# Routed layers of a graph network: experts ranked from the logits, softmax weights after the row numbers, a second product split around the turned rows

**Profile.** The page is one execution under the profiler, slowest core; times in us unless marked ns, Lnnn a source line. Parts: engine busy times, 40 slices in busy tenths (PEclk is TensorE's granted clock), DMA queues, the critical chain, the costliest instruction groups (busy, mean ns, idle before and its releaser), DMA issues.

```text
span 927.9 us, 15512 instructions
## 1 busy us (share of the span) xinstructions
PE 860.1 (93%) x5657; PEld 691.2 (74%) x5657; DVE 436.2 (47%) x1410; ACT 282.4 (30%) x629; POOL 178.7 (19%) x181
## 2 busy tenths in 40 slices
PE   6999998899999999899987779999999999999896
PEld 4786656799999877688966668787787755666765
DVE  7889655522222331642357986522436143440623
ACT  4221552222222114233336983333211112115210
POOL 3001000222221200035425873000100300000230
PEclk9999999999999999999997999999999999999999
DMA  8403002398995603249542000254200100312695
GB/s 296 166 2 96 1 1 56 103 332 318 325 329 213 237 1 137 56 137 314 181 152 96 1 2 1 76 196 147 91 1 1 35 0 1 137 43 94 223 382 214
DMA packets 28151, 120.49 MB, mean 130 GB/s; under 512 B 5539, under 2 KB 10175, under 8 KB 20275
## 3 DMA queue, kind: packets, MB, share of 16 engines
q1 hardware_dynamic: 22514, 104.47, 31.9%
q0 software_dynamic: 5280, 14.95, 4.6%
q10 hardware_dynamic: 285, 0.13, 0.1%
HBM read 106.18 MB, written 13.36 MB: 129 GB/s over the span
## 4 chain that ended last, share of the span: by engine, by line
PE 75%; DVE 14%; issue 4%; ACT 3%; DMA 2%; POOL 1%; DVEq 1%; SPq 0%; POOLq 0%; ACTq 0%
PE PS L856 8%; PE PS L489 6%; PE PS L871 5%; PE PS L923 4%; PE PS L501 4%; PE PS L575 4%; PE PS L907 4%; PE PS L663 3%; PE PS L1316 3%; PE PS L455 3%; PE PS L987 3%; PE PS L998 3%; PE PS L947 2%; PE PS L759 2%; PE PS L472 2%
## 5 line engine op out<-in xcount | busy, mean ns | idle before, releaser
L455 PE MATMUL PS<-const 128*128 128x128 f32 x678 | 88.1, 283 | 5.5 <-DVE X L1412 2.2
L455 PEld LDWEIGHTS PS<-const 128*128 128x128 f32 x678 | 82.1, 196 | 11.4 <-issue 4.1
L856 PE MATMUL PS<-HT,ring 128*128 128x128 f32 x680 | 79.1, 275 | 3.3 <-DVE HT L1575 1.7
L856 PEld LDWEIGHTS PS<-HT,ring 128*128 128x128 f32 x680 | 78.4, 192 | 4.6 <-issue 3.9
L2803 POOL DMA_INDIRECT slot_rows<-ST,route x41 | 41.4, 1010 | 148.9 <-ACT ST L2522 96.0
L2748 POOL TENSOR_TENSOR col<-col,power 125x4 f32<-125x4 f32 (+2 forms) x13 | 11.9, 919 | 292.2 <-DVE col L1405 212.5
L2841 POOL TENSOR_TENSOR arena<-arena,ring 125x625 f32<-125x625 f32 x40 | 55.7, 1419 | 28.0 <-ACT arena L2610 24.2
L1987 DVE TENSOR_TENSOR HT<-HT,PS 128x256 f32<-128x256 f32 (+1 forms) x51 | 19.1, 376 | 88.7 <-ACT HT L2511 70.5
L871 PE MATMUL PS<-ring,HT 128*128 128x256 f32 x204 | 46.8, 380 | 0.0
L1799 DVE TENSOR_SCALAR HT<-MB 125x628 bf16<-125x628 f16 x106 | 40.0, 377 | 10.0 <-PE PS L663 5.8
L663 PE MATMUL PS<-HT 125*128 125x126 bf16 x530 | 39.0, 230 | 3.5 <-DVE HT L1800 3.4
(11 more groups left out here) (482 smaller groups left out, 1668.4 us busy)
## 6 DMA issues: line engine op xcount, KB each, us to landing
ring<-in_experts SPq DMA_DIRECT2D x17, 1386.0 KB, 6.6
ring<-in_experts SPq DMA_DIRECT2D x17, 768.0 KB, 6.5
ring<-in_experts SPq DMA_DIRECT2D x11, 1026.0 KB, 7.5
arena<-in_experts SPq DMA_DIRECT2D x10, 1024.0 KB, 10.6
ring<-in_experts SPq DMA_DIRECT2D x7, 1024.0 KB, 8.8
arena<-in_experts SPq DMA_DIRECT2D x6, 1026.0 KB, 8.4
arena<-in_gnn SPq DMA_DIRECT2D x5, 1024.0 KB, 5.7
ring<-in_experts SPq DMA_DIRECT2D x8, 513.0 KB, 3.7
```

The lines of the kernel that those rows point to most:

```text
L455: pe.matmul(PS[:, bank, at:at + 128], ident, ident, start=True, stop=True)
L856: mm = pe.matmul(PS[:, bank, at:at + SLOTS], both[:, j, k, m * 128:(m + 1) * 128], xs[0][i % 2][:, k, :], start=(k == 0), stop=(k == KD - 1))
```

**Starting point.**

| | before |
|---|---|
| time, median of 3 (lowest to highest) | 929.78 us (929.6 to 930.07) |
| the profiled execution: its time, its span | 929.73 us, 927.9 us |
| TensorE (PE) busy | 860.1 us, 93% |
| VectorE (DVE) busy | 436.2 us, 47% |
| ScalarE (ACT) busy | 282.4 us, 30% |
| chain that ended last | PE 75%, DVE 14%, issue 4%, ACT 3%, DMA 2% |
| mean granted clock of TensorE | 0.985 |
| experts' products of layer 0, first product of the first block to the last second product | 166.4 to 303.1 us |
| the same of layer 1 | 398.8 to 465.9 us |

**Computes.**

```python
# layer 0: silu experts, two of eight
probs = jax.nn.softmax(flat @ router_w.T, axis=-1)
tp, ti = jax.lax.top_k(probs, TOPK)
tp = tp / (jnp.sum(tp, axis=-1, keepdims=True) + 1e-09)
weights = jnp.sum(tp[..., None] * jax.nn.one_hot(ti, NE, dtype=flat.dtype), axis=1)
out = jnp.zeros_like(flat)
for e in range(NE):
    hh = jax.nn.silu(flat @ w1[e].T) * (flat @ w3[e].T)
    out = out + weights[:, e:e + 1] * (hh @ w2[e].T)
# layer 1: gelu experts, two of eight, softmax over the two picked logits
# layer 3: one expert of eight, its weight is its softmax probability
H = jax.nn.gelu(xf @ W1 + b1, approximate=False)
probs = jax.nn.softmax((H @ Wg + bg) / TEMP, axis=-1)
assign = jnp.argmax(probs, axis=-1)
```

**Change tried.** In `routing` the comparison reads the logits in layers 0 and 3 also, not the softmax probabilities. Row maximum and subtraction stand behind `chosen`, and sum, reciprocal and product of the softmax behind the row numbers. In layers 0 and 1 the second product of the last block that was picked by matmul is cut in two halves: the next block's rows are turned ahead of the first half, and the second half stands behind the turning of the block after. In layer 3 the counting of rows (`places`) stands ahead of the last tile's transposes, and ScalarE's exponential behind its copies of the tiles. Some `stay_busy` counts are smaller.

```diff
@@ -789,7 +789,7 @@
             def places(L):
 
                 bank = dve_bank()
-                stay_busy(bank, {0: 13, 1: 9, 3: 0}[L])
+                stay_busy(bank, {0: 9, 1: 8, 3: 0}[L])
                 pe.wait_ge(pattern_ready, 5)
                 pe.wait_ge(chosen_ready, NTH[L] + 1)
                 pe.matmul(PS[0:TP, bank, 0:(NT + 1) * NX], upper, chosen.rearrange("p t e -> p (t e)"),
@@ -861,16 +861,17 @@
                                                start=(k == 0), stop=(k == KD - 1))
                         mm.then_inc(pair_full, 1)
 
-                def down(i):
+                def down(i, k0=0, k1=M0):
                     w2_ = ring[:, i % 2, WIDE0:SLOT0].rearrange("p (k n) -> p k n", k=M0)
                     pe.wait_ge(narrow_in[i % 2], 16 * (i // 2 + 1))
                     pe.wait_ge(pair_taken, 3 * (i + 1))
                     if i >= 2:
                         pe.wait_ge(ys_taken, BASE[0] + i - 1)
-                    for k in range(M0):
+                    for k in range(k0, k1):
                         mm = pe.matmul(PS[:, 5 + i % 2, 0:D], gated[i % 2][:, k, :], w2_[:, k, :],
                                        start=(k == 0), stop=(k == M0 - 1))
-                    mm.then_inc(ys_full, 1)
+                    if k1 == M0:
+                        mm.then_inc(ys_full, 1)
 
                 stay_busy(3, 5)
                 pick_rows(0, 0)
@@ -878,16 +879,15 @@
                 slot_table(0)
                 up(0, (1, 2))
                 emptied()
-                stay_busy(7, 6)
-                down(0)
+                stay_busy(7, 4)
                 turn_rows(0, 1)
+                down(0, 0, M0 // 2)
                 for i in range(1, BLOCKS[0] + 1):
                     if i < BLOCKS[0]:
                         up(i)
                     if i + 1 < BLOCKS[0]:
                         turn_rows(0, i + 1)
-                    if i > 1:
-                        down(i - 1)
+                    down(i - 1, M0 // 2 if i == 1 else 0)
                 pe.wait_ge(ys_taken, BASE[0] + BLOCKS[0])
 
             def moe(L, blocks, floats1):
@@ -989,15 +989,16 @@
                         if m % 2:
                             mm.then_inc(act1_full, 1)
 
-                def down(i):
+                def down(i, k0=0, k1=M1):
                     w2_ = expert1[i % 7][:, KD * HID1:KD * HID1 + M1 * D].rearrange("p (k n) -> p k n", k=M1)
                     pe.wait_ge(act1_taken, M1 * (i + 1))
                     if i >= 2:
                         pe.wait_ge(ys_taken, BASE[1] + i - 1)
-                    for k in range(M1):
+                    for k in range(k0, k1):
                         mm = pe.matmul(PS[:, 5 + i % 2, 0:D], acted1[i % 2][:, k, :], w2_[:, k, :],
                                        start=(k == 0), stop=(k == M1 - 1))
-                    mm.then_inc(ys_full, 1)
+                    if k1 == M1:
+                        mm.then_inc(ys_full, 1)
 
                 stay_busy(3, 5)
                 pick_rows(1, 0)
@@ -1008,15 +1009,14 @@
                 emptied()
                 stay_busy(7, 4)
                 down(0)
-                down(1)
                 turn_rows(1, PICKED[1])
+                down(1, 0, M1 // 2)
                 for i in range(PICKED[1], BLOCKS[1] + 1):
                     if i < BLOCKS[1]:
                         up(i)
                     if i + 1 < BLOCKS[1]:
                         turn_rows(1, i + 1)
-                    if i > PICKED[1]:
-                        down(i - 1)
+                    down(i - 1, M1 // 2 if i == PICKED[1] else 0)
                 pe.wait_ge(ys_taken, BASE[1] + BLOCKS[1])
                 bias2(1)
                 emptied()
@@ -1276,8 +1276,9 @@
                     hidden_turned[t] = n["a"]
 
                 for t in range(NT):
+                    if t == NT - 1:
+                        places(3)
                     turn_hidden(t)
-                places(3)
                 slot_table(3)
                 emptied()
 
@@ -1634,24 +1635,18 @@
                 else:
                     taken(dve.tensor_copy(lg, logit))
                 own_banks()
-                link(dve.tensor_reduce(s5[0], lg, AX.X, ALU.max))
-                dve.tensor_tensor(ev, lg, wide(s5[0]), ALU.subtract).then_inc(logit_ready, 1)
-                if L != 1:
-                    dve.wait_ge(exp_ready, L + 1)
-                    link(dve.tensor_reduce(s5[1], ev, AX.X, ALU.add))
-                    link(dve.reciprocal(s5[2], s5[1]))
-                    link(dve.tensor_tensor(pr, ev, wide(s5[2]), ALU.mult))
-                by, weight = (lg, ev) if L == 1 else (pr, pr)
+                weight = ev if L == 1 else pr
                 greater = gate64[:, 0].rearrange("p t (e j) -> p t e j", e=NX)
-                other = by.unsqueeze(2).broadcast_to([TP, NT, NX, NX])
-                own = by.unsqueeze(3).broadcast_to([TP, NT, NX, NX])
+                other = lg.unsqueeze(2).broadcast_to([TP, NT, NX, NX])
+                own = lg.unsqueeze(3).broadcast_to([TP, NT, NX, NX])
                 before8 = CONST(const, "before8", TP).unsqueeze(1).broadcast_to([TP, NT, NX * NX])
                 link(dve.tensor_tensor(greater, other, own, ALU.subtract))
                 link(dve.scalar_tensor_tensor(gate64[:, 1], gate64[:, 0], 0.0, before8, ALU.is_ge, ALU.mult))
                 link(dve.scalar_tensor_tensor(gate64[:, 0], gate64[:, 0], 0.0, gate64[:, 1], ALU.is_gt, ALU.max))
                 link(dve.tensor_reduce(rank, greater, AX.X, ALU.add))
                 dve.tensor_scalar(chosen[:, 0:NT, :], rank, K - 0.5, None, ALU.is_lt).then_inc(chosen_ready, 1)
-
+                link(dve.tensor_reduce(s5[0], lg, AX.X, ALU.max))
+                dve.tensor_tensor(ev, lg, wide(s5[0]), ALU.subtract).then_inc(logit_ready, 1)
                 link(dve.tensor_tensor(hot_, rank.unsqueeze(2).broadcast_to([TP, NT, K, NX]),
                                        iota[:, 0:K].unsqueeze(1).unsqueeze(3).broadcast_to([TP, NT, K, NX]),
                                        ALU.is_equal))
@@ -1729,8 +1724,11 @@
                 link(dve.scalar_tensor_tensor(empty_, dest_, pairs - 0.5, unused_row[:, 0:blocks], ALU.is_lt, ALU.mult))
                 dve.scalar_tensor_tensor(to_row[:, 0:blocks], dest_, -float(pairs), empty_, ALU.add,
                                          ALU.add).then_inc(rows_ready, 1)
-                if L == 1:
-                    dve.wait_ge(exp_ready, L + 1)
+                dve.wait_ge(exp_ready, L + 1)
+                if L != 1:
+                    link(dve.tensor_reduce(s5[1], ev, AX.X, ALU.add))
+                    link(dve.reciprocal(s5[2], s5[1]))
+                    link(dve.tensor_tensor(pr, ev, wide(s5[2]), ALU.mult))
                 link(dve.tensor_tensor(picked_[:, 0], hot_, weight.unsqueeze(2).broadcast_to([TP, NT, K, NX]), ALU.mult))
                 link(dve.tensor_reduce(mix_, picked_[:, 0], AX.X, ALU.add))
                 if K == 2:
@@ -2706,9 +2704,9 @@
                         act.activation(hidden_rows[t][:, half * 512:(half + 1) * 512], PS[0:TP, b, :],
                                        ACT.Copy).then_inc(act_free, 1)
 
-                gating(3)
                 for t in range(NT):
                     take_hidden(t)
+                gating(3)
                 turn_comb()
                 for i in range(BLOCKS[3]):
                     act.wait_ge(xs_full, BASE[3] + 2 * i + 1)
```

**Outcome.** About level: a run takes 0.35% less time than it did.

The changed kernel took 925.73 us in the median of 22 runs, 921.02 to 929.36, against 929.08 us, 925.65 to 931.0, for the kernel before in 22 runs beside it. The ratio is 0.9965, 95% interval 0.9951 to 0.9979: 3.3 us faster, between 2.0 and 4.6 us. Each kernel scatters over 4 to 8 us from run to run, so a difference of a single microsecond is read from the traces, at fixed points of the program, and not from the medians.

A forecast was written before the change was run, and what follows sets the result against it. TensorE was taken to bound the expert blocks, behind a serial VectorE chain from logits to gather. Gains of 2.5 (layer 0), 0.8 (layer 1) and 0.2 (layer 3) sum to 3.5 us, giving 926.3 us, range 924.2 to 928.6.

The forecast's parts named there:

- Ranks earlier in layer 0: Layer 0's routing: comparison starts where the row maximum did, so everything up to the gather comes 1.42 us earlier.
- Rows turned first in layer 0: Layer 0's second block: rows turned once the gather lands, some 4 us after issue; start near 175.2, 2.5 us gained.
- the early end (3.3): Layer 0's second block: 3.3 us gained if the gather lands early, against 2.5 expected and 1.4 if late.
- From there the blocks follow one another without gaps, and the gain stays.: Layer 0 after its second block starts: no gaps between blocks, and the 2.5 us gain is kept.
- The rival: a clock that falls.: Ahead of layer 0's blocks: granted clock falls, costing some 5 us against 3.5 gained, 931.5 us; chance of slower 0.05.
- Layer 1, forecast 0.8 us: Layer 1: 0.35 us leave the chain, the split could bring another 1.3, most possibly given back; counted 0.8 us.
- The forecast give-back by gathers: Layer 1, 30 us later: a gather takes 8.25 us on the chain; if transfers set its end, most of 1.3 is lost.
- Layer 3, forecast 0.2 us: Layer 3: ranks 1.4 us earlier, but transposes hold counts back and softmax precedes the bias product's weights; counted 0.2 us.

**Why the prediction was right in its time, and where its steps were off.**

The forecast was 926.3 us in a range of 924.2 to 928.6; the kernel took 925.73 us, 3.3 us less than before, where 3.5 were forecast. The main cause of the measured outcome is that layer 0's second expert block (the first whose rows are gathered) starts 3.39 us earlier (174.33 instead of 177.72 us): 1.42 us because the ranks are taken from the logits and the softmax stands behind the row numbers, and 1.97 us because the block's rows are turned when their gather lands and not behind a whole second product. With the routing order alone the second block started at 176.30 us and the kernel gained 1.5 us; with the second product split around the turned rows, and the old routing, it started at 175.75 us and the kernel gained 2.1 us. The two gains add up to 3.6 us, about the 3.3 of the whole change, and with layer 1's split undone the kernel still ran at 0.9960 of before. The run with the new routing order also holds that of layer 3, which never ran alone. In the traces of the whole change only 0.65 to 1.00 us of layer 0's lead outlasts the way to the next layer, so it is the largest gain that they show and does not by itself account for the 3.3 us. So the close agreement with the forecast is partly luck: the block's gain was taken too small, and its loss further on, which is larger than that error, was left out.

- **Ranks earlier in layer 0, 1.42 us.** Forecast 1.42, measured 1.42 with that part alone. The gather was issued 1.39 us earlier, so maximum and subtraction did fit into the wait for the counts.
- **Rows turned first in layer 0.** Here the size of a term was off. The gather was taken to land some 4 us after its issue; it landed 3.12 us after (the chain shows 169.59 to 172.71 us). So the second block gained 3.39 us and not 2.5, just past the early end (3.3) of the span given for it. VectorE's copy of the turned rows lay behind the first half of the second product, as forecast, and the other half left 0.45 of the 1.74 us of waiting ahead of the third block.
- **"From there the blocks follow one another without gaps, and the gain stays."** The first half held: the lead was 3.46 us at layer 0's last second product, 294.46 instead of 297.92 us. The second half is the step that failed. Behind layer 0 two things took back 2.5 us of it in the first trace, 2.8 in the second. From the last product to the fourth additions of the rows brought back, 18.0 to 18.2 us passed in all four traces with the whole change to layer 0, 16.9 in both of before: 1.2 us. In the first trace it is the first copy of the rows from DRAM, 4.52 us from issue to landing instead of 3.30. And the filling matmuls that bridge this stretch, 13.22 us of them, then ended 1.44 to 1.53 us before the normalised rows came (0.23 and 0.30 before); the granted clock fell to 0.50, and the first products of the next layer took 9.77 to 10.34 us instead of 8.68. With 65 filling products instead of 58, they took 8.68 us again, at a granted clock of 1.00, and the layer's next product began at 325.52 us instead of 326.91 to 327.26.
- **The rival: a clock that falls.** It was named, at the wrong place. Ahead of layer 0's blocks TensorE waited 0.69 us for the gather and the 40 first products behind it took 4.63 us, at full rate. The fall came 140 us later, behind a stretch whose fillers the change had left alone, and cost 1.1 to 1.7 us, not 5. The forecast's own terms for this case, 5 us lost against 3.5 gained, give 931.3 us and not 931.5.
- **Layer 1, forecast 0.8 us.** The ranking's part is 0.34 us (from the logits to the first product 9.92 us against 10.26, both without a half clock in between). The split moves the third block 1.3 us ahead as forecast; to the layer's last second product 65.1 us with it and 65.8 without are means of ranges that overlap. With layer 1's split undone the kernel ran at 0.9960 of before, with it at 0.9965. The forecast give-back by gathers (they take 7.64 and 8.16 us of the chain after, 8.25 in one trace of before, 7.20 and 8.13 in the other) is compatible with this and not shown.
- **Layer 3, forecast 0.2 us.** From the start of its logits to the first product of its first block it took 21.76 us before and 21.40 after (853.85 to 875.25 us): 0.36 us. The counts came before the last eight transposes, and TensorE's table of row numbers began 11.10 us behind the logits instead of 12.13; the softmax, for whose weights TensorE now waited 0.50 us, took most of that back.

Summed up from the traces: 0.65 to 1.00 us is left of layer 0's lead at the next layer's product; with 0.34, 0 to 0.7, and 0.36 that gives 1.4 to 2.4 us. The measured 3.3 us has an interval of 2.0 to 4.6: the two overlap, but the sum is low. One stretch that the forecast did not name may hold the rest. From the first product of layer 3's first block to the end of the program it took 50.6 and 51.8 us in the two traces of before, 50.0 with the split alone, and 49.4 to 49.8 in the five with layer 3's new order. Whether that belongs to the change is open, as the steps between the traces (50.0 against 49.8) are small beside the 1.2 us between two traces of one kernel. One trace's span differs from the sum by more than that, partly through what comes and goes in one kernel, such as a half clock in layer 1's picked rows: 1.6 us in one trace of before and none in the other. "TensorE: Matmul & The Clock Gate" of the Trainium skill says in its section "What's actually happening", of the number of slow matmuls at the start of a kernel, that it is "run-variable". This case agrees, there in the middle of a kernel, with 4.12 and 2.50 us for the same 20 products of the same kernel.

Why the rows come back 1.2 us later stays open. The copies are issued right behind the last scatter in both kernels (at 306.74 us before, 303.27 after), by the same code. It is not the lead alone: with the split alone layer 0 was 2.04 us ahead and the way took 16.92 us, with the routing order alone it was 1.42 us ahead and took 17.69. It was not tried to move or delay them.

**What to carry to other kernels.**

Put work that only a later consumer needs (here the softmax) behind the results that start a transfer, and let an engine take up what has landed before a long piece of its own work; a cut piece of that work then fills the gap that the next dependency leaves. Filling matmuls have a fixed count: after a change ahead of them, look in the trace at whether they still end where the awaited data arrive, because an idle 1.4 to 1.5 us there cost another 1.1 to 1.7 at half clock. Where runs scatter by 4 to 8 us, compare starts at fixed points of two traces of each kernel.

**What the runs showed of the hardware.**

TensorE waited 1.44 to 1.53 us ahead of ten short transposes, and 0.24 to 0.35 us behind them, in the three traces with 58 filling products and the whole change to layer 0. In all three the granted clock was 1.00 before that wait and 0.50 from 317 us on, in the first from 316 us, while the transposes still ran. After waits of 0.23, 0.30, 0.30 and 1.06 us at the same place, in four other traces, it stayed at 1.00. In layer 1's picked rows equal waits (0.81 to 0.82 us) were followed by half clock in three traces (4.12, 4.12 and 4.03 us for 20 products) and by full clock in five, two traces of one kernel among them.
